# A two-layer cross-attention kernel on eight cores: loads in a new order, the bias rows as two loads, v behind k1, and a new order of instructions and PSUM banks

## The chip, the cores and the metric

The kernel runs on the eight cores of one Trainium2 chip, one batch element on each core, with no exchange between them. The time is that of the device for the slowest core, in microseconds (us), as the median of several runs. TensorE (PE) has 2.4 and 1.2 GHz as its two clock levels. The other engines are VectorE (DVE), ScalarE (ACT), GpSimd (POOL) and SyncE (SP), which issues the loads.

## The reference

Per batch element, `x` is 112 x 256, the context `y` 375 x 256, all in float32. The first layer is a self-attention with 16 heads of 16, then a cross-attention to `y`, and a feed-forward part beside them that reads the layer's input; the second layer is a single-head cross-attention with a mask.

```python
x1 = layernorm(x, ln1);  q, k, v = split(x1 @ sa_wqkv)          # 16 heads
sa = softmax(mask(q @ k.T / 16)) @ v
res = x + sa @ sa_wproj + sa_bproj
k2, v2 = split(layernorm(y, ln2) @ ed_wkv);  q2 = layernorm(res, ln2) @ ed_wq
res = res + softmax(q2 @ k2.T / 16) @ v2 @ ed_wproj + ed_bproj
res = res + relu(layernorm(x, ln3) @ ff_w1 + ff_b1) @ ff_w2 + ff_b2
# second layer
q1 = res @ Wq.T + bq;  k1 = y @ Wk.T + bk;  v1 = y @ Wv.T + bv
out = softmax(where(mask == 0, -1e9, q1 @ k1.T)) @ v1 + res
```

## The kernel before

Everything is in one pass with no loop: each step handles one tile of up to 128 partitions, and each engine has a program of its own, kept together by semaphores. The order of steps on PE, ACT and DVE is written by hand in three tables (`PE_ORDER`, `ACT_ORDER`, `DVE_ORDER`, lines 46 to 76). An engine works its table strictly in order; a step that stands in the ACT or the DVE table is evicted by that engine. In `PE_ORDER` the number behind `@` is the PSUM bank, of eight; a step waits until the tile that used its bank before has been evicted (`emptied`, through `into` and `after`). POOL has a fixed program (lines 298 to 338), SP issues the loads in the order of lines 276 to 292 on one queue, and ACT issues two small ones (`cols`, the packed vectors of gains and biases, and `pad`).

The steps that the change and the prediction touch:

- `warm` and `sa_hide`: 512-column matmuls of zeros at the start. `warm` keeps PE at work; `sa_hide` clears a bank for the self-attention scores, and `sa_m` then copies the additive mask `hide` into it.
- `cols`: PE transposes the packed vectors, DVE copies them to `chan`. ACT waits for that before its first step (line 356).
- `x_hat`, `x_T`: `x` is normalised by DVE, transposed by PE in two chunks; each chunk is evicted twice, as `x1T` (for q, k, v) and `x3T` (for the feed-forward part `ffn_up`).
- `q`, `k`, `sa_s`: projections, then the self-attention scores of all heads, added to the masks in four banks (line 719). `sa_s` waits for all four masks and, in two halves, for q 0 and k 0, then q 1 and k 1.
- `sa_max`, `sa_sub`, `sa_exp`, `sa_t`, `sa_pv`, `sa_R`, `sa_half`, `sa_proj`: softmax, transposed probabilities, product with `v`, projection. `ln2_stats` adds `xb` (which POOL makes of `x` and the bias row, line 332) and normalises; `ln2_T` transposes, `q2` projects.
- `k1` is the second layer's key projection from `yT` and `wkT` (line 804), `v` the first layer's value projection (line 713). `y_stats`, `yhat`, `y_T` normalise and transpose the context for `k2` and `v2`.
- `x_s`, `x_max`, `x_exp`, `x_t`, `x_pv`, `x_half`, `x_proj`: the cross-attention; `pre_T` transposes the sum of the other terms. `l1_...` and `v1` are the second layer.

A name such as `w_sb` in a row stands for `w1_sb` or `w2_sb`, `wq_sb` for the three query weights, `wkv_sb` for `wkv2_sb`, since numbers in names are left out.

Of the kernel before, what the change touches and what calls it, by code (L numbers as in the profile page):

```python
# [38 lines left out]
def steps(text):  # L39
# [8 lines left out]
    warm 1 6 @0, sa_hide 2 @1, sa_hide 1 @2, warm 1 5 @4, x_T 0 @7, pad @0, x_T 1 @4, k 0 @5, q 0 @0, k 1 @7,
    q 1 @4, sa_s, v @5, k1 0 @0, k1 1 @7, sa_t 3 @4, sa_t 1 @2, ffn_up 0 @6, sa_t 2 @1, sa_t 0 @3, y_T 1 @5,
    y_T 0 @2, ffn_up 4 @4, sa_pv 0 @3, sa_pv 1, sa_pv 2 @1, sa_pv 3, ffn_up 7 @5, sa_R 0 @6, sa_R 1 @4, ffn_up 5 @7,  # L50
    ffn_up 1 @0, sa_half @6, sa_proj, ffn_up 2 @4, k2 1 @3, k2 0 @1, ln2_T 0 @0, ln2_T 1 @2, v2 0 @7, q2 0 @6,
    v2 1 @0, x_s 1 3 @2, x_s 1 0 @4, x_s 1 1 @1, x_s 1 2 @5, ffn_up 6 @6, q2 1 @3, v2 2 @7, x_s 0 1 @0, x_s 0 0 @6,
    x_s 0 3 @1, x_s 3 2 @3, ffn_up 3 @4, ffn_d 0 @5, ffn_d 1, ffn_d 2, x_s 2 3 @2, x_s 2 0 @7, x_s 2 1 @4,
    x_s 0 2 @3, ffn_d 3, ffn_d 4, ffn_d 5, x_s 3 3 @6, x_s 2 2 @1, x_s 3 1 @0, x_s 3 0 @2, x_t 1 0 @4, ffn_d 6,
    ffn_d 7, x_t 0 0 @7, x_t 0 1 @3, x_t 2 2 @1, x_t 0 2 @4, x_t 2 1 @5, x_t 2 0 @2, x_t 1 2 @0, x_t 3 0 @6,
    x_t 1 1 @3, x_t 3 1 @1, x_t 3 2 @0, pre_T 0 @2, x_R 1 @6, x_R 0 @7, x_pv 0 0 @4, x_pv 0 1, x_pv 0 2,
# [3 lines left out]
    """)  # L60
ACT_ORDER = steps("""
    x_T 0, sa_m 2, sa_m 0, sa_m 3, q 0, k 1, q 1, sa_exps 3, sa_exp 1, sa_exp 2, sa_exp 0, sa_t 1, sa_t 3, sa_t 0,
    sa_t 2, y_T 1, ffn_up 0, k1 1, sa_R 0, sa_R 1, ffn_up 1, ffn_up 5, k2 0, ffn_up 7, k2 1, v2 0, x_exp 1 1, q2 1,
    x_exp 1 0, x_exp 1 2, x_exp 1 3, v2 2, x_exp 3 2, x_exp 0 0, x_exp 0 3, x_exp 0 1, x_exp 2 3, x_exp 2 1,
    x_exp 2 0, x_exp 0 2, x_exp 2 2, x_t 1 0, x_exp 3 0, x_exp 3 1, x_exp 3 3, x_t 1 2, x_t 2 0, x_t 0 0, x_t 1 1,
    x_t 3 1, pre_T 0, q1 1, v1 0, l1_exp, v1 2, l1_t 0, l1_t 1
    """)
DVE_ORDER = steps("""
    x_stats, identb, padb, cols, x_hat, pad, x_T 1, sa_m 1, k 0, y_stats, sa_max 1, sa_max 3, sa_sub 1, sa_max 2,
    sa_max 0, sa_sub 2, sa_sub 0, v, sa_sum 1, sa_sum 0, sa_rec 0, sa_sum 2, ffn_up 4, sa_rec 1, k1 0, sa_mul 0,  # L70
    sa_mul 1, y_T 0, ln2_stats, ln2_hat, ln2_T 0, ln2_T 1, ffn_up 2, q2 0, v2 1, x_max 1 1, ffn_up 6, x_max 1 0,
    x_max 1 2, x_max 1 3, x_max 3 2, ffn_up 3, x_max 0 0, x_max 0 3, x_max 0 1, x_max 2 3, x_max 2 1, x_max 0 2,
    x_max 2 0, x_max 2 2, x_max 3 0, x_max 3 3, x_max 3 1, pre2, x_rec 0, x_t 0 1, x_t 2 2, x_rec 1, x_t 3 0,
    x_t 0 2, x_t 2 1, x_R 0, x_t 3 2, x_R 1, x_mul 0, x_mul 1, pre_T 1, r2, q1 0, l1_max, l1_rec, v1 1, l1_r2,
    l1_out 0, l1_out 1
# [33 lines left out]
def build_program(nc):  # L109
    def given(name, shape, dt=F32):  # L110
        return nc.dram_tensor(name, shape, dt, kind="ExternalInput").ap()
# [22 lines left out]
    with ExitStack() as ctx:  # L134
        def sb(name, shape, dt=F32):
            return ctx.enter_context(nc.sbuf_tensor(name, shape, dt))
# [15 lines left out]
        brow = sb("brow", [T, 2, C])  # L152
# [799 lines left out]
```

## Time and profile before

| | |
|---|---|
| median of 3 runs | 57.59 us (56.87 to 59.49) |
| the profiled execution | 57.58 us |
| its span, slowest core | 55.7 us (54.8 to 55.7 over the eight cores) |
| PE busy | 50.7 us (91%) |
| DVE, ACT, POOL busy | 34.8, 29.2, 10.7 us |
| moved by DMA | 6.49 MB, nearly all of it until 25 us |

The span goes from a core's first to its last instruction; the rest of the time lies around it. Busy shares say how long an engine was at work, not whether it could have started sooner: for that the timeline (what an engine does, and what ended its idle time) and the time from a load's issue to its landing are read.

### The profile page before, as it was taken

The numbers are of one execution on the slowest core, as the hardware profiler recorded it, in microseconds if no ns is written. First come the engines' busy times: TensorE is split into PE (matmuls) and PEld (weight loads), VectorE is DVE, ScalarE is ACT, GpSimd is POOL, SyncE is SP. The second block draws the span as 40 slices with busy tenths as digits, with TensorE's granted clock in tenths as the row PEclk, the third lists the DMA queues.
The fourth block names the chain that finished last, engine by engine and source line by source line (L and its number), as shares of the span: only waits on it lengthen the run. The fifth ranks groups of instructions, "written<-read, shape, count | busy, mean of one in ns | idle before, by whom it ended". The sixth has DMA issues, their size and how long they took to land.

```text
span 55.7 us, 1356 instructions; the slowest of 8 cores (54.8 to 55.7 us)
## 1 busy us (share of the span) xinstructions
PE 50.7 (91%) x442; PEld 36.8 (66%) x442; DVE 34.8 (62%) x101; ACT 29.2 (52%) x89; POOL 10.7 (19%) x30
## 2 busy tenths in 40 slices
...
GB/s 0 158 140 243 224 320 309 324 306 281 329 353 306 326 291 275 227 106 21 0 12 0 6 0 0 0 0 0 0 0 12 0 0 0 0 0 0 12 41 41
DMA packets 2706, 6.49 MB, mean 117 GB/s; under 512 B 320, under 2 KB 796, under 8 KB 2444
## 3 DMA queue, kind: packets, MB, share of 16 engines
...
## 4 chain that ended last, share of the span: by engine, by line
PE 50%; DMA 25%; SPq 10%; DVE 4%; issue 3%; POOL 2%; ACT 1%; DVEq 0%; POOLq 0%
DMA brow<-rows 25%; SPq L271 10%; PE banks L678 10%; PE banks L842 9%; PE banks L820 7%; PE banks L833 6%; PE banks L852 4%; PE banks L673 4%; PE banks L898 3%; PE banks L878 3%; PE banks L863 2%; PE banks L779 2%; POOL xb L332 1%; POOL rstd L309 1%; DVE rhat L593 1%
## 5 line engine op out<-in xcount | busy, mean ns | idle before, releaser
L418 ACT ACTIVATE prob<-banks,mx_x 112x375 f32<-112x375 f32 x16 | 9.0, 575 | 2.3 <-DVE mx_x L600 1.9
L600 DVE TENSOR_REDUCE mx_x<-banks 112x1 f32<-112x375 f32 x16 | 7.8, 539 | 1.8 <-PE banks L833 1.8
L673 PEld LDWEIGHTS banks<-x3T,w_sb 128*128 128x128 f32 x32 | 4.2, 191 | 1.7 <-issue 1.1
L673 PE MATMUL banks<-x3T,w_sb 128*128 128x112 f32 x32 | 5.0, 284 | 0.2 <-issue 0.2
L842 PEld LDWEIGHTS banks<-identf,prob 112*128 112x128 f32 x48 | 4.7, 141 | 0.7 <-ACT prob L418 0.5
L842 PE MATMUL banks<-identf,prob 112*128 112x112 f32 x48 | 5.0, 260 | 0.0
L691 PE MATMUL banks<-warm 128*128 128x512 bf16 x7 | 3.8, 630 | 1.2 <-DVE warm L471 1.2
L820 PE MATMUL banks<-w_sb,hT 128*112 128x256 f32 x16 | 4.0, 385 | 0.0
L576 DVE COPY prob2T<-banks 128x448 f32<-128x448 f32 x6 | 3.4, 616 | 0.4 <-PE banks L842 0.4
L328 POOL TENSOR_SCALAR yhat<-y_in,rstd,shift 128x256 f32<-128x256 f32 x3 | 3.6, 1223 | 0.1
L309 POOL TENSOR_TENSOR rstd<-veps,half 112x1 f32<-112x1 f32 (+1 forms) x3 | 2.0, 670 | 8.3 <-DVE veps L465 8.3
L833 PE MATMUL banks<-k2T,qT_x 32*112 32x375 f32 x32 | 3.6, 518 | 0.0
L418 ACT ACTIVATION_READ_ACCUMULATOR prob<-banks,mx_x 112x1 f32 x16 | 3.3, 204 | 0.0
L820 PEld LDWEIGHTS banks<-w_sb,hT 128*112 128x112 f32 x16 | 2.6, 177 | 0.9 <-issue 0.5
L678 PE MATMUL banks<-wkv_sb,xsT 128*128 128x256 f32 x12 | 3.2, 388 | 0.0
L421 ACT COPY prob2T<-banks 128x448 f32<-128x448 f32 x6 | 2.8, 551 | 0.6 <-PE banks L842 0.6
L678 PE MATMUL banks<-wvT_sb,yT_sb 128*128 128x256 f32 x12 | 2.9, 381 | 0.0
L673 PE MATMUL banks<-yT_sb,wkT_sb 128*128 128x375 f32 x8 | 2.8, 487 | 0.2 <-DMA wkT_sb<-wkT 0.2
L373 ACT ACTIVATE k2T<-banks,keep 128x375 f32<-128x375 f32 x2 | 1.2, 578 | 3.3 <-PE banks L673 3.3
L436 ACT ACTIVATE q1T<-banks,chan 128x112 f32<-128x112 f32 x1 | 0.4, 353 | 4.6 <-PE banks L673 4.6
L673 PE MATMUL banks<-xsT,wkv_sb 128*128 128x375 f32 x8 | 2.7, 480 | 0.0
L852 PE MATMUL banks<-prob2T,v2z 128*32 128x112 f32 x96 | 2.5, 260 | 0.0
...
## 6 DMA issues: line engine op xcount, KB each, us to landing
w_sb<-w SPq DMA_DIRECT2D x2, 1024.0 KB, 13.9
wq_sb<-wq SPq DMA_DIRECT2D x3, 256.0 KB, 11.2
wproj_sb<-wproj SPq DMA_DIRECT2D x2, 256.0 KB, 13.9
wkv_sb<-wkv SPq DMA_DIRECT2D x1, 512.0 KB, 13.3
y_in<-y SPq DMA_DIRECT2D x1, 384.0 KB, 6.3
yT_sb<-yT SPq DMA_DIRECT2D x1, 384.0 KB, 7.6
wk_sb<-wk SPq DMA_DIRECT2D x1, 256.0 KB, 3.0
wv_sb<-wv SPq DMA_DIRECT2D x1, 256.0 KB, 6.9
```

Of the source, the lines that this page charges most:

```text
L271: sp.dma_start(dst, src).then_inc(loaded[name], 16)
L328: pool.tensor_scalar(yhat[:, j, :], y_in[:, j, :], rstd[:, 2 + j:3 + j], shift[:, j:j + 1], ALU.mult, ALU.subtract).then_inc(yhat_set, 1)
L418: act.activation(prob2[:, h, 0:J], tile(t)[0:T, 0:J], ACT.Exp, bias=mx["x"][:, h:h + 1], accum_out=sums["x"][:, h:h + 1]).then_inc(emptied ...
L576: dve.tensor_copy(prob2T[:, n, r, :, :], tile(s)[:, 0:NR * T].rearrange("p (q t) -> p q t", q=NR))\
L600: dve.tensor_reduce(mx["x"][:, h:h + 1], tile(f"x_s {n} {r}")[0:T, 0:J], AX.X, ALU.max, negate=True)\
L673: last = mm(t, wt[:, c, c0:c0 + P], rhs[:, c, :], start=(c == 0), stop=(c == CC - 1))
L678: last = mm(t, src[c], wt[:, c, c0:c0 + width], start=(c == 0), stop=(c == CC - 1))
L691: mm(banks[:, b, :], warm[:, 0:P], warm[:, :], start=True, stop=True)
L820: last = mm(of_bank("ffn_d 0")[0:T, 0:C], hT[:, n, :], w2[:, n, :], start=(n == 0), stop=(n == FC - 1))
L833: mm(of_bank(s)[0:T, 0:J], qT["x"][rows_r, c, :], k2T[rows_r, b, c, :], start=True, stop=True)\
L842: last = tr(t[:, T * i:T * i + T], prob2[:, h, P * r:P * r + P], identf[0:T, 0:T])
L852: last = mm(t[W * i:W * i + W, 0:T], v2z[:, r, b, P * c + W * i:P * c + W * i + W], prob2T[:, n, r, i, :], start=(b == r == 0), stop=(b == ...
```

## The change

The loads on SP's queue get a new order: `y` goes from fourth to second place, `wq` and `wk` change places behind it, `wkT` and `yT` come ahead of `wv`; behind `w1` the order is `mask`, `wkv2`, `wproj`, the two bias rows, `w2`, `wq2`, and the last three as before. The two bias rows, so far one broadcast load of 512 columns (`rows`, 224 KB in SBUF), become two of 256 (`bv`, then `bproj`), each with its own buffer and semaphore. The three tables of steps are written anew: with other banks, another share of evictions between ACT and DVE, six `warm` matmuls instead of seven, `v` behind `k1`. No arithmetic changes.

```diff
 PE_ORDER = steps("""
-    warm 1 3 @0, warm 1 4 @1, warm 1 2 @2, sa_hide 0 @3, warm 1 1 @4, cols @5, sa_hide 3 @6, warm 1 7 @7,
...
+    sa_hide 3 @0, warm 1 7 @1, warm 1 4 @2, warm 1 3 @3, cols @4, sa_hide 2 @5, warm 1 5 @6, sa_hide 0 @7,
...
-    rows = given("rows", [1, 2 * C])
+    bproj_d = given("bproj", [1, C])
+    bv_d = given("bv", [1, C])
...
             load("x", x_in[:, :], x)
+            load_weight("y", y_in, y)
+            load_weight("wq", wq, wq_d)
             load_weight("wk", wk, wk_d)
-            load_weight("wq", wq, wq_d)
-            load_weight("y", y_in, y)
+            load_weight("wkT", wkT, wkT_d)
+            load_weight("yT", yT, yT_d)
             load_weight("wv", wv, wv_d)
-            load_weight("yT", yT, yT_d)
-            load_weight("wkT", wkT, wkT_d)
             load_weight("w1", w1, w1_d)
+            load("mask", mk_in[:, :], mask)
+            load_weight("wkv2", wkv2, wkv2_d)
+            load_weight("wproj", wproj, wproj_d)
+            load("bv", bv[:, :], bv_d.to_broadcast([T, C]))
+            load("bproj", bproj[:, :], bproj_d.to_broadcast([T, C]))
+            load_weight("w2", w2, w2_d)
             load_weight("wq2", wq2, wq2_d)
-            load_weight("wproj", wproj, wproj_d)
-            load_weight("wkv2", wkv2, wkv2_d)
-            load("rows", brow[:, :, :].rearrange("p n c -> p (n c)"), rows.to_broadcast([T, 2 * C]))
-            load_weight("w2", w2, w2_d)
-            load("mask", mk_in[:, :], mask)
             load_weight("wvT", wvT, wvT_d)
...
-            pool.wait_ge(loaded["rows"], 16)
-            pool.tensor_tensor(xb[:, :], x_in[:, :], brow[:, 0, :], ALU.add).then_inc(xb_set, 1)
+            pool.wait_ge(loaded["bproj"], 16)
+            pool.tensor_tensor(xb[:, :], x_in[:, :], bproj[:, :], ALU.add).then_inc(xb_set, 1)
...
-                    dve.wait_ge(loaded["rows"], 16)
-                    dve.tensor_tensor(r2b[:, :], tile(s)[0:T, 0:C], brow[:, 1, :], ALU.add).then_inc(emptied[BANK[s]], 1)
+                    dve.wait_ge(loaded["bv"], 16)
+                    dve.tensor_tensor(r2b[:, :], tile(s)[0:T, 0:C], bv[:, :], ALU.add).then_inc(emptied[BANK[s]], 1)
```

What stands where now, at the three places of which the prediction speaks. The line numbers of the changed kernel are two higher here. First DVE, from the statistics of `x` on, before:

```order
L465 TENSOR_SCALAR veps<-mv 112x1
L485 CAST identb<-identf 128x128
L487 TENSOR_REDUCE keep<-identf 128x1 x2
L493 MEMSET onesb 1x112
L495 TENSOR_SCALAR padb<-padu 1x112
L491 COPY chan<-banks 128x28
L481 TENSOR_SCALAR xhat<-x_in,mv,rstd 112x256
L508 TENSOR_TENSOR hide<-banks,causal 112x112
L469 TENSOR_SCALAR x1T<-banks,chan 128x112
L469 TENSOR_SCALAR x3T<-banks,chan 128x112
L500 CAST banks<-hide 112x448
```

The same place of DVE's program with the change:

```order
L467 TENSOR_SCALAR veps<-mv 112x1
L483 TENSOR_SCALAR xhat<-x_in,mv,rstd 112x256
L495 MEMSET onesb 1x112
L497 TENSOR_SCALAR padb<-padu 1x112
L487 CAST identb<-identf 128x128
L489 TENSOR_REDUCE keep<-identf 128x1 x2
L510 TENSOR_TENSOR hide<-banks,causal 112x112
L493 COPY chan<-banks 128x28
L460 BN_STATS stats<-y_in 128x6 x3
L464 BN_AGGR mv<-stats 128x2 x3
L467 TENSOR_SCALAR veps<-mv 128x3
L502 CAST banks<-hide 112x448
```

`xhat` moved to the front, `chan` behind `hide`, the statistics of `y` ahead of the mask copy; the two evictions of `x_T 1` left DVE. They went to ACT, whose program behind its first activation reads, before:

```order
L353 ACTIVATE x1T<-banks,chan 128x112
L353 ACTIVATE x3T<-banks,chan 128x112
L429 CAST banks<-hide 112x448 x3
L376 ACTIVATE qT_sa<-banks 128x112
L369 ACTIVATE kT_sa<-banks,keep 128x112
L370 ACTIVATE kT_sa<-banks,keep 128x112
L376 ACTIVATE qT_sa<-banks 128x112
L406 ACTIVATE prob,sums_sa<-banks,mx_sa 112x112 x4
```

ACT's program at the same place with the change:

```order
L355 ACTIVATE x1T<-banks,chan 128x112
L355 ACTIVATE x3T<-banks,chan 128x112
L355 ACTIVATE x1T<-banks,chan 128x112
L355 ACTIVATE x3T<-banks,chan 128x112
L431 CAST banks<-hide 112x448 x2
L378 ACTIVATE qT_sa<-banks 128x112
L431 CAST banks<-hide 112x448
L378 ACTIVATE qT_sa<-banks 128x112
L371 ACTIVATE kT_sa<-banks,keep 128x112
L372 ACTIVATE kT_sa<-banks,keep 128x112
L408 ACTIVATE prob,sums_sa<-banks,mx_sa 112x112 x4
```

Both chunks of `x_T` are now ACT's, and the third mask copy stands between the two q. Last PE, from the projections of q and k to the first `ffn_up`, before (`x1T,wk_sb` is k, `yT_sb,wkT_sb` k1, `identf,prob` is `sa_t`, `x3T,w_sb` is `ffn_up`):

```order
L710 MATMUL banks<-x1T,wk_sb 128x112 x2
L710 MATMUL banks<-x1T,wq_sb 128x112 x2
L710 MATMUL banks<-x1T,wk_sb 128x112 x2
L710 MATMUL banks<-x1T,wq_sb 128x112 x2
L731 MATMUL banks<-kT_sa,qT_sa 112x112 x16
L678 MATMUL banks<-wv_sb,x1T 112x256 x2
L673 MATMUL banks<-yT_sb,wkT_sb 128x375 x4
L742 MATMUL banks<-identf,prob 112x112 x8
L673 MATMUL banks<-x3T,w_sb 128x112 x2
```

The same piece of PE's program with the change:

```order
L712 MATMUL banks<-x1T,wq_sb 128x112 x4
L712 MATMUL banks<-x1T,wk_sb 128x112 x4
L733 MATMUL banks<-kT_sa,qT_sa 112x112 x16
L675 MATMUL banks<-yT_sb,wkT_sb 128x375 x4
L680 MATMUL banks<-wv_sb,x1T 112x256 x2
L744 MATMUL banks<-identf,prob 112x112 x4
L787 MATMUL banks<-identf,yhat 128x128 x3
L744 MATMUL banks<-identf,prob 112x112 x8
L675 MATMUL banks<-x3T,w_sb 128x112 x2
```

Both q now come ahead of both k, `v` (wv_sb) behind `k1`, and three `sa_t` with one `y_T` (identf,yhat) ahead of the first `ffn_up`.

## Rows read from the trace of the kernel before

**Rows 1.** Spans of the cores: last to end, and one of the quicker.

```profile
core 2: 55.7 us, clock 1.000
...
core 7: 54.9 us, clock 1.000
```

**Rows 2.** Timeline, core 2, PE: start us, us, line, what, count, [idle <- releaser].

```profile
1.19 1.46 PE L691 MATMUL banks<-warm 128*128 128x512 bf16 x3 [1.19 <-DVE warm L471]
...
7.28 0.71 PE L710 MATMUL banks<-x1T,wk_sb 128*128 128x112 f32 x4 [0.26 <-ACT x1T L353]
...
9.27 1.11 PE L731 MATMUL banks<-kT_sa,qT_sa 32*112 32x112 f32 x32
10.31 1.12 PE L678 MATMUL banks<-wv_sb,x1T 128*112 128x256 f32 x4
11.61 2.76 PE L673 MATMUL banks<-yT_sb,wkT_sb 128*128 128x375 f32 x8 [0.18 <-DMA wkT_sb<-wkT]
14.20 0.93 PE L742 MATMUL banks<-identf,prob 112*112 112x112 f32 x8
15.34 0.67 PE L673 MATMUL banks<-x3T,w_sb 128*128 128x112 f32 x4 [0.21 <-issue]
...
24.57 0.41 PE L773 MATMUL banks<-identf,rhat 112*128 112x112 f32 x2 [0.21 <-DVE rhat L593]
```

**Rows 3.** Core 2, SP's issue of wkT; loads: KB, us from issue to landing.

```profile
3.52 0.43 SPq L271 DMA_DIRECT2D wkT_sb<-wkT  x1
...
y_in<-y SPq DMA_DIRECT2D x1, 384.0 KB, 6.3
yT_sb<-yT SPq DMA_DIRECT2D x1, 384.0 KB, 7.6
...
wkT_sb<-wkT SPq DMA_DIRECT2D x1, 256.0 KB, 8.0
...
w_sb<-w SPq DMA_DIRECT2D x1, 1024.0 KB, 11.3
```

**Rows 4.** Timelines of cores 7 (PE), 6 (PE) and 3 (DVE).

```profile
15.09 0.67 PE L673 MATMUL banks<-x3T,w_sb 128*128 128x112 f32 x4 [0.20 <-issue]
...
11.37 2.76 PE L673 MATMUL banks<-yT_sb,wkT_sb 128*128 128x375 f32 x8 [0.82 <-DMA wkT_sb<-wkT]
...
12.56 2.76 PE L673 MATMUL banks<-yT_sb,wkT_sb 128*128 128x375 f32 x8 [1.57 <-DMA wkT_sb<-wkT]
...
5.46 0.41 DVE L481 TENSOR_SCALAR xhat<-x_in,mv,rstd 112x256 f32<-112x256 f32 x1
```

**Rows 5.** Timeline, core 2, DVE, from x's statistics to those of y.

```profile
4.23 0.22 DVE L485 CAST identb<-identf 128x128 bf16<-128x128 f32 x1
...
4.81 0.16 DVE L491 COPY chan<-banks 128x28 f32<-128x28 f32 x1
5.01 0.41 DVE L481 TENSOR_SCALAR xhat<-x_in,mv,rstd 112x256 f32<-112x256 f32 x1
6.88 0.28 DVE L508 TENSOR_TENSOR hide<-banks,causal 112x112 bf16<-112x112 f32 x1 [1.46 <-PE banks L700]
...
8.68 1.07 DVE L458 BATCH_NORM_STATS2 stats<-y_in 128x6 f32<-128x256 f32 x3
```

**Rows 6.** Timeline, core 2, ACT, ahead of self-attention.

```profile
6.69 0.44 ACT L353 ACTIVATE x1T<-banks,chan 128x112 f32<-128x112 f32 x1 [3.50 <-PE banks L704]
...
7.36 1.47 ACT L429 CAST banks<-hide 112x448 f32<-112x448 bf16 x3
...
9.40 0.26 ACT L376 ACTIVATE qT_sa<-banks 128x112 f32<-128x112 f32 x1
```

**Rows 7.** Chain of work that ended last, core 2: start us, us, what.

```profile
6.88 13.72 DMA brow<-rows
...
28.17 0.63 PE banks L673 x4
28.80 0.45 PE banks L779 x4
...
47.35 1.49 PE banks L878 x4
```

More of the change, by code:

```diff
@@ L46 @@
 PE_ORDER = steps("""
-    warm 1 3 @0, warm 1 4 @1, warm 1 2 @2, sa_hide 0 @3, warm 1 1 @4, cols @5, sa_hide 3 @6, warm 1 7 @7,
[L48 to L56, printed above, removed]
@@ L57 @@
-    x_pv 2 0 @5, x_pv 1 0, x_pv 2 1, x_pv 1 1, x_pv 1 2, x_pv 2 2, x_pv 3 0, x_pv 3 1, x_pv 3 2, pre_T 1 @3,
-    x_half @7, x_proj, v1 0 @1, q1 0 @2, q1 1 @0, l1_s @6, l1_r2 @4, v1 2 @5, v1 1 @3, l1_t 0 @7, l1_t 1 @2,
-    l1_out 0 @0, l1_out 1 @1
+    sa_hide 3 @0, warm 1 7 @1, warm 1 4 @2, warm 1 3 @3, cols @4, sa_hide 2 @5, warm 1 5 @6, sa_hide 0 @7,
+    sa_hide 1 @1, warm 1 1 @2, pad @3, x_T 0 @6, warm 1 2 @2, x_T 1 @2, q 0 @3, q 1 @4, k 0 @6, k 1 @2, sa_s,
+    k1 0 @3, k1 1 @4, v @2, sa_t 0 @6, y_T 0 @0, sa_t 2 @7, sa_t 1 @5, ffn_up 3 @1, y_T 1 @3, sa_t 3 @2,
@@ new lines @@
+    ffn_up 0 @7, ffn_up 7 @0, sa_R 0 @6, sa_pv 0 @1, sa_pv 2 @5, sa_pv 3, sa_pv 1, ffn_up 4 @2, sa_R 1 @3, v2 1 @6,
+    sa_half @3, sa_proj, ffn_up 1 @1, k2 1 @5, k2 0 @3, ln2_T 0 @2, ln2_T 1 @4, ffn_up 5 @5, ffn_up 2 @0, q2 0 @2,
+    v2 0 @4, x_s 1 0 @0, x_s 0 3 @3, x_s 0 2 @7, x_s 0 1 @2, q2 1 @6, ffn_d 0 @5, ffn_d 1, x_s 1 2 @4, x_s 1 1 @1,
+    x_s 3 0 @6, x_s 1 3 @0, v2 2 @7, ffn_d 2, ffn_d 3, x_s 0 0 @3, x_s 3 1 @2, x_s 2 3 @7, x_s 2 2 @0, ffn_up 6 @1,
+    x_t 1 2 @4, ffn_d 4, ffn_d 5, x_s 3 3 @6, x_s 2 0 @3, x_s 2 1 @1, x_s 3 2 @4, x_t 0 0 @0, ffn_d 6, ffn_d 7,
@@ L60 @@
+    x_t 0 1 @7, x_R 0 @2, x_t 1 0 @4, x_t 3 2 @6, x_t 0 2 @5, x_t 3 0 @3, x_t 2 0 @2, x_t 2 2 @1, pre_T 1 @0,
+    x_t 1 1 @6, x_t 3 1 @5, pre_T 0 @2, x_t 2 1 @4, x_R 1 @7, x_pv 0 0 @6, x_pv 0 1, x_pv 0 2, x_pv 2 0 @1,
+    x_pv 2 1, x_pv 2 2, x_pv 1 0, x_pv 1 1, x_pv 1 2, x_pv 3 0, x_pv 3 1, x_pv 3 2, x_half @7, x_proj, v1 1 @4,
+    q1 0 @0, q1 1 @5, l1_s @3, v1 2 @6, v1 0 @2, l1_r2 @1, l1_t 0 @7, l1_t 1 @0, l1_out 0 @5, l1_out 1 @4
     """)
 ACT_ORDER = steps("""
-    x_T 0, sa_m 2, sa_m 0, sa_m 3, q 0, k 1, q 1, sa_exps 3, sa_exp 1, sa_exp 2, sa_exp 0, sa_t 1, sa_t 3, sa_t 0,
@@ L63 @@
[L63 to L66, printed above, removed]
+    x_T 0, x_T 1, sa_m 0, sa_m 3, q 0, sa_m 1, q 1, k 1, sa_exps 3, sa_exp 0, sa_exp 2, sa_exp 1, v, sa_t 2, y_T 0,
```

26 lines of the change are left out of this document (16 added, 10 removed).

## Prediction, made before the changed kernel ran

> **What bounds the kernel now.** I read the spans of all cores first, then TensorE's timeline, the loads, and DVE and ACT ahead of self-attention. The reader is to see one engine, TensorE (PE), that hardly rests once it has data, and a front part in which loads decide when it can start.
>
> The time is that of the slowest core. Cores 2 and 7 differ by 0.8 us [rows 1], the size of effect to look for here. The profiled execution took 57.58 us, 1.88 us more than its span of 55.7 us; it stands at the median of the three runs, 57.59 us.
>
> On core 2, PE goes from warm-up to q and k (7.28), the self-attention scores (9.27), v (10.31) and k1 (11.61, after waiting for wkT), to the first transposed probabilities at 14.20 [rows 2]. Then it waits 0.21 us, and ffn_up 0 starts at 15.34. The row names no releaser, but w1 is issued just behind wkT, at about 4.0, and takes 11.3 us: it lands at 15.3 [rows 3]. From there to the LayerNorm transposes at 24.57 [rows 2] PE has work all the way. So the front is set by landings until about 15.3, and the rest by the amount of PE work.
>
> Other cores say the same. Core 7 waits 0.82 us for wkT, yet starts ffn_up at 15.09 after its 0.20 us wait, and ends at 54.9 [rows 1, 4]. Core 6 gets wkT late, has PE idle for 1.57 us, starts k1 at 12.56, and is with core 2 the slowest. An arrival at ffn_up near 15.1 means a span of about 54.9.
>
> **The change part by part.**
>
> *The new load order.* Landings follow the volume issued ahead. The old y, fourth, 1008 KB in all with x (112), wk and wq (256 each), was issued at about 2.1 and lands at 8.4; yT (1648 KB in all) lands near 10.6, wkT (1904 KB) at 11.5 [rows 3]. The new order puts y at 496 KB, wq at 752, wk at 1008, wkT at 1264, yT at 1648, wv at 1904. By the same volumes wk comes at 8.4, yT at 10.6, wv at 11.5, and w1 (2928 KB) stays at 15.3. So k1 can start from 10.6 instead of 11.5, a gain of 0.9, if PE is ready; wk is late by what y was.
>
> *PE ahead of the scores.* Before, the row of identb to chan lies ahead of xhat on DVE: 4.23 to 4.97, about 0.74 us, and costs nothing, since xhat is only computed at 5.01 to 5.42 [rows 5]. Now the same instructions, and the 0.28 us hide as well, stand behind xhat and ahead of chan. So chan is ready at 5.42 + 0.74 + 0.28 = about 6.4. ACT's first x1T needs chan; in before it starts at 6.69 and issues one eviction each 0.33 us (two, then the masks at 7.36) [rows 6]. Now ACT has four evictions, as DVE's two come over: 6.45 + 4 x 0.34 = 7.8. Then two mask copies (1.47 us for three: 0.98), q 0 (0.16, an estimate from its 0.26 us row, which overlaps its neighbours), the third mask (0.49): 9.45. The scores need all masks, so their first half starts at 9.5. q 1 and the two k evictions, about 0.6 by the 0.26 us row, end at 10.1; the second half, 0.55 of the 1.11 us [rows 2], at 10.7. In before the scores were done when v started, 10.31.
>
> DVE is the other gate: y's statistics (1.07 us [rows 5], and the aggregation) from 6.4 and a mask lie inside the wait for wk at 8.4, for y itself is expected between x and that, well before 6.4. q 0 and q 1 run in the meantime; k 0 ends near 8.9 and DVE's two k rows, 0.6, at 9.5: no later than ACT.
>
> *v behind k1.* PE is ready for k1 at 10.7, yT is there at 10.6: no wait to speak of on either side. This bounds a gain: k1 cannot start earlier than yT. k1 (11.61 to 14.20, 2.59) ends at 13.3 and v (1.0) at 14.3, where core 2 before had both done at 14.20 [rows 2]. DVE's seven score instructions (four maxima, three subtractions) and the three exps take as long as before, so PE can do sa_t 0 and sa_t 2 (0.93 us for two [rows 2]) until 15.15 or so; y_T 0, whose operand POOL now makes earlier, stands between them. It is work that before does later, so I leave it out of the comparison. w1 at 15.3 is then first needed by ffn_up 3, two steps later: the 0.21 us wait goes. What v covered has gone too: before, PE had v to do while wkT was under way; if yT is late now, nothing is left in front of it.
>
> So the arrival at the old ffn_up point is 15.15 against 15.34 on core 2 and 15.09 on core 7: a gain of 0.2 on the one, a loss of 0.05 on the other.
>
> *Rows as two loads.* The old broadcast lands at 20.6 (13.72 us from its issue [rows 7]); POOL then adds it, and PE waits 0.21 us at 24.57 for what follows from it. bproj now ends at 4084 KB instead of 4176, about 0.4 earlier; the residual is needed when sa_proj ends, near 21.3. The 0.21 us go. The extra SP issue (0.43 us, as wkT's) has five loads behind it, all issued over 10 us before they are used: free. If this cover were gone, each of them would be 0.4 us late.
>
> *The orders and banks from 15 us on.* The same PE instructions stand in another order. Between the old ffn_up point and ln2_T there is one ffn_up less and one v2 more; it comes back later. By walking the new rows with their banks I find two waits: sa_pv 3 for ACT's copy of sa_t 3, about 0.2, and x_s 2 1 for DVE's ffn_up 6, about 0.2. Against them, pre_T 1 no longer stands between x_pv and x_half, about 0.15, and two waits above go. I take this part at zero; from below it could be -1.2 (third rival), from above +0.4.
>
> **The sum.** Core 2: 55.7 - 0.2 (arrival) - 0.2 (bias) = 55.3 us. A core like 7 stays at 54.95. The slowest core now is one whose x lands late: core 3 computes xhat 0.45 later than core 2 (5.46 against 5.01 [rows 4, 5]), which before cost nothing, as w1 held everyone. Now the whole chain from xhat to the scores moves with it: 54.95 + 0.45 = 55.4. Both ways give 55.3 to 55.4, and since x need not be so late on any core I take 55.2: with the 1.88 us around it 57.1 us, 0.8% below the profiled 57.58. Bounds of the front: yT's landing allows 0.05 less; k1 as late as core 6's gives 1.0 more.
>
> **The rivals.**
>
> *Slower: a late load with no cover.* If yT, wkT or wk lands late on one of eight cores, PE stands idle, with v behind it. At core 6's 12.56 for k1, v ends at 12.56 + 2.59 + 1.0 = 16.2, where 14.3 is forecast: +1.9 on 54.9 is 56.8, and 58.7 us. It counts as slower from k1 at about 12.6. For it: core 6 shows such a landing [rows 4]. Against: what was late there was the last of 1904 KB; yT ends 256 KB sooner.
>
> *Clock: warm-up is shorter.* PE begins with 512-column matmuls; three take 1.46 us [rows 2], about 0.43 each from start to start, which is the 1.2 GHz level, though the granted clock is listed as 1.00. Before x_T there are now 9 of them instead of 11, and after the fourth PE waits for cols. If the rise to 2.4 GHz came only behind the scores, q and k (7.28 to 9.27, 1.99 us) would take twice as long, of which the wait for wk hides some 0.8: +1.2 us, about 58.4 us. Against: q, k and the scores themselves keep PE busy.
> The Trainium skill, "TensorE: Matmul & The Clock Gate", section "What's actually happening", has the clock throttled by default and released by activity. By that rule removing warm-up work speaks against this change; the slow first rows agree, and no row here shows a rise held back.
>
> *Faster: hidden waits go.* A busy PE can hide waits. Four ffn_up or other rows right behind an x_s take 0.63 us (28.17) where the same shape takes 0.45 (28.80), and the l1 scores take 1.49 for half of what k1 does in 2.59, 0.2 too much [rows 2, 7]. With some 4 x 0.18 + 0.2 + 0.2 = 1.1 us of them gone the time would be 56.0 us. Against: the new order also switches from x_s to other shapes four times, and l1_s still waits for q1.
>
> *Nothing changes:* PE's work is the same, and the arrival is set by w1 as before: 57.6 us.
>
> **How the numbers follow.** Forecast and no change 0.60 (0.45 and 0.15), the late load 0.14, the clock 0.08, hidden waits 0.18. About 2% is what a measurement of this kernel tells from no change: 56.44 to 58.74 around 57.59. Faster by more: the third rival and a little of the forecast, 0.2; slower by more: most of the late load and part of the clock, 0.15; within, 0.65. The range from 56.0 (hidden waits) to 58.5 (clock and the mild part of late loads) leaves out about 0.2.
>
> **What would show it.** Right: k1 starts at 10.6 to 11.1 on every core with v behind it, no wait for wkT or w1, the scores start near 9.5 released by ACT's mask, ln2_T waits for nothing but PE, and the cores differ by x's landing. Wrong: k1 released by a DMA after 11.5; q or k released by wk after 9; an engine wait over 0.3 us between 15 and 50 us; 512-column spacing still 0.43 us past 8 us.

## The result and the profile after

| | before | changed |
|---|---|---|
| median (lowest to highest), side by side | 57.48 us (56.87 to 59.49), 4 runs | 59.68 us (59.23 to 59.79), 4 runs |
| the profiled execution | 57.58 us | 59.79 us |
| its span, slowest core (quickest) | 55.7 us (54.8) | 57.9 us (55.1) |
| PE busy on the slowest core | 50.7 us (91%) | 51.2 us (88%) |

The ratio is 1.040, with a 95% interval of 1.030 to 1.051: slower, where 57.1 us was forecast, and outside its range of 56.0 to 58.5. Ratios here compare undisturbed executions only, so they can differ from those of the medians.

The spans, against [rows 1]:

```profile
core 0: 55.4 us, clock 1.000
...
core 2: 57.0 us, clock 1.000
core 3: 57.7 us, clock 1.000
...
core 6: 57.9 us, clock 1.000
```

Three cores end at 55.1 to 55.6, near the 55.2 that was forecast, though no quicker than the cores of the kernel before (54.8 to 55.7); five end at 56.7 to 57.9. Core 0 shows the plan at work. PE's timeline there, in columns as [rows 2]:

```profile
6.93 1.50 PE L712 MATMUL banks<-x1T,wq_sb 128*128 128x112 f32 x8 [0.21 <-ACT x1T L355]
8.27 1.06 PE L712 MATMUL banks<-x1T,wk_sb 128*128 128x112 f32 x8
9.64 1.16 PE L733 MATMUL banks<-kT_sa,qT_sa 32*112 32x112 f32 x32 [0.31 <-DVE kT_sa L525]
10.73 2.79 PE L675 MATMUL banks<-yT_sb,wkT_sb 128*128 128x375 f32 x8
...
15.88 0.61 PE L675 MATMUL banks<-x3T,w_sb 128*128 128x112 f32 x4
...
24.37 0.36 PE L775 MATMUL banks<-identf,rhat 112*128 112x112 f32 x2
...
25.57 0.61 PE L781 MATMUL banks<-xqT,wq_sb 128*128 128x112 f32 x4
```

What went wrong elsewhere has two places. The first is in front of k1. Core 2 at the same place:

```profile
7.01 2.20 PE L712 MATMUL banks<-x1T,wq_sb 128*128 128x112 f32 x8
9.01 1.91 PE L712 MATMUL banks<-x1T,wk_sb 128*128 128x112 f32 x8
10.85 0.66 PE L733 MATMUL banks<-kT_sa,qT_sa 32*112 32x112 f32 x16
...
12.29 2.79 PE L675 MATMUL banks<-yT_sb,wkT_sb 128*128 128x375 f32 x8
```

The second place is at ln2_T and q2. Core 6 has its clock up in time (k1 at 11.40), but is the slowest:

```profile
25.68 0.45 PE L775 MATMUL banks<-identf,rhat 112*128 112x112 f32 x2 [0.47 <-DVE rhat L595]
...
28.03 0.67 PE L781 MATMUL banks<-xqT,wq_sb 128*128 128x112 f32 x4 [0.84 <-issue]
```

Behind the first wait stands the bias row. In POOL's timeline of core 6:

```profile
22.27 0.73 POOL L334 TENSOR_TENSOR xb<-x_in,bproj_sb 112x256 f32<-112x256 f32 x1 [8.77 <-DMA bproj_sb<-bproj]
```

and its load in the chain of work, which answers to [rows 7]:

```profile
7.43 14.70 DMA bproj_sb<-bproj
22.27 0.74 POOL xb L334
23.10 0.44 DVE res L590
```

bproj lands at 22.1 on core 6, at 21.1 to 22.1 on cores 1, 2, 4 and 6, and at 18.8 to 19.6 on the others. Behind the second wait stands wq2. These are its issue on core 6, then its KB and time from issue to landing there:

```profile
8.69 0.45 SPq L272 DMA_DIRECT2D wq_sb<-wq  x1
...
wq_sb<-wq SPq DMA_DIRECT2D x1, 256.0 KB, 19.3
```

It lands at 8.69 + 19.3 = 28.0; on core 0 it takes 15.0, and lands at 23.4. PE's row says "issue" as releaser, and q2 starts as wq2 lands. Core 6 loses 0.67 us against core 0 until k1 (PE's transpose of `cols` starts at 3.71 there, after a wait of 0.63 us, and at 3.04 on core 0), 0.64 more until ln2_T and 1.15 more until q2: 2.46 us, and its span is 2.5 longer.

### The profile page after: what moved, and what is told of

Read it like the earlier page. It is cut to its first block, busy times and chain, and to the rows that moved or that the text cites. A ratio compares the mean times of both kernels' runs of the same rounds, so it can differ in the third digit from the quotient of the medians.

```text
span 57.9 us, 1354 instructions; the slowest of 8 cores (55.1 to 57.9 us)
## 1 busy us (share of the span) xinstructions
PE 51.2 (88%) x441; PEld 37.0 (64%) x441; DVE 34.1 (59%) x99; ACT 29.9 (52%) x91; POOL 10.7 (19%) x30
## 4 chain that ended last, share of the span: by engine, by line
PE 49%; DMA 25%; SPq 11%; DVE 5%; issue 4%; POOL 1%; ACT 1%; DVEq 0%; POOLq 0%
DMA bproj_sb<-bproj 25%; SPq L272 11%; PE banks L844 9%; PE banks L680 8%; PE banks L822 6%; PE banks L835 6%; PE banks L675 4%; PE banks L854 4%; PE banks L900 3%; PE banks L880 3%; PE banks L781 2%; PE banks L865 2%; POOL xb L334 1%; DVE k1T L642 1%; PE banks L775 1%
## 5 line engine op out<-in xcount | busy, mean ns | idle before, releaser
L844 PE MATMUL banks<-identf,prob 112*128 112x112 f32 x48 | 5.6, 261 | 0.0
L445 ACT ACTIVATE l1p<-banks,l1neg 112x375 f32<-112x375 f32 x1 | 0.6, 573 | 7.0 <-DVE l1neg L623 7.0
L423 ACT COPY prob2T<-banks 128x448 f32<-128x448 f32 x7 | 3.5, 536 | 0.9 <-PE banks L844 0.9
L693 PE MATMUL banks<-warm 128*128 128x512 bf16 x6 | 3.4, 634 | 0.0
L722 PE MATMUL banks<-warm 128*128 128x512 bf16 x4 | 2.3, 621 | 1.2 <-DVE warm L473 1.2
L540 DVE TENSOR_REDUCE mx_sa<-banks 112x4 f32<-112x448 f32 x4 | 2.2, 616 | 1.4 <-PE banks L733 1.4
L355 ACT ACTIVATE x1T<-banks,chan 128x112 f32<-128x112 f32 x2 | 0.9, 444 | 3.8 <-DVE chan L493 3.8
## 6 DMA issues: line engine op xcount, KB each, us to landing
wkv_sb<-wkv SPq DMA_DIRECT2D x1, 512.0 KB, 11.6
```

The costliest lines, as they stand in the source:

```text
L423: act.copy(prob2T[:, n, r, :, :], tile(s)[:, 0:NR * T].rearrange("p (q t) -> p q t", q=NR))\
L693: mm(banks[:, b, :], warm[:, 0:P], warm[:, :], start=True, stop=True)
L844: last = tr(t[:, T * i:T * i + T], prob2[:, h, P * r:P * r + P], identf[0:T, 0:T])
```

## The experiments

They start from the changed kernel, but for cool_before, split_only, split_apart, v_behind and v_copy, which start from the kernel before.

**One_rows: the bias rows as one load again.**

```diff
-            load("bv", bv[:, :], bv_d.to_broadcast([T, C]))
-            load("bproj", bproj[:, :], bproj_d.to_broadcast([T, C]))
+            load("rows", brow[:, :, :].rearrange("p n c -> p (n c)"), rows.to_broadcast([T, 2 * C]))
```

> Changed kernel, with the two bias rows loaded as one broadcast of 512 columns again, at the place of the two; all else as changed. Theory loads, split: the two 256-column broadcasts are what slows the queue on every second core (bproj at 21.1 to 22.1 us there against 18.8 to 19.6 on the others): the rows land by 20 on every core, w2 by 24 and wq2 by 25, and q2 0 waits for nothing; cores slow by clock remain, so the time falls only to about 59.3 (clock cores at 57.0 to 57.7). Theory loads, contention: the slow half of the cores is slow for another reason (two cores share what feeds them): rows still land 2 us later on half of the cores, wq2 at 26.5 to 28. Theory clock alone: no change, 59.7.

59.63 us, ratio 1.038 (1.030 to 1.047). The row's load on core 6:

```profile
6.67 0.69 SPq L270 DMA_DIRECT2D brow<-rows  x1
...
brow<-rows SPq DMA_DIRECT2D x1, 224.0 KB, 12.2
```

It lands at 18.8 to 19.7 on all eight cores, wq2 at 22.5 to 24.2, and no core waits at ln2_T or q2. So the split made the loads late. The time stays, as cores 0, 2, 3 and 4 have their clock up for good only at 11.1 to 11.6 (57.3 to 57.6; core 0 had it from 4.33 to 7.75 and lost it); the other four end at 55.3 to 55.6.

**Wq2_early: wq2 ahead of w2 again.**

```diff
+            load_weight("wq2", wq2, wq2_d)
             load_weight("w2", w2, w2_d)
-            load_weight("wq2", wq2, wq2_d)
```

> Changed kernel, with wq2 ahead of w2 on SP's queue (w2 is first needed 2 us later than wq2, and is four times its size); all else as changed. Theory loads: wq2 lands about 3 us earlier, by 24 us on every core, and the wait of q2 0 (0.84 us on core 6) goes; w2 lands as late as wq2 did, up to 28, and ffn_d 0 needs it at about 28: core 6 falls by 0.8 to 1.5 us to 56.4 to 57.1. Cores slow by clock stay at 57.0 to 57.7, so the time stays at 59 to 59.5. Theory clock alone: no change.

60.27 us, 1.037 (1.024 to 1.050). No wait at q2, wq2 lands by 23.4. bproj is still late, at 21.5 to 22.4 on cores 1, 3, 4 and 7, and ln2_T waits 0.57 for it on core 1. Cores 3, 5 and 7 had the late clock. Either edit, this one or one load for the rows, ends the wait at q2: wq2 was late by the split, and its late place had taken the reserve. It explains little of the time.

**Cols_late: PE's transpose of cols three steps later.** My first idea on the clock was PE's pause for cols (0.63 us on core 6, 0.72 on core 3) among the warm matmuls.

```diff
-    sa_hide 3 @0, warm 1 7 @1, warm 1 4 @2, warm 1 3 @3, cols @4, sa_hide 2 @5, warm 1 5 @6, sa_hide 0 @7,
-    sa_hide 1 @1, ...
+    sa_hide 3 @0, warm 1 7 @1, warm 1 4 @2, warm 1 3 @3, sa_hide 2 @5, warm 1 5 @6, sa_hide 0 @7,
+    cols @4, sa_hide 1 @1, ...
```

> Changed kernel, with the transpose of cols moved three steps later on PE (behind sa_hide 0), so that PE does not stand still ahead of it (0.6 to 0.75 us on five of the eight cores of the changed kernel). Nothing else differs. Theory clock (the pause holds back the rise of PE's clock to 2.4 GHz, which on cores 2, 3 and 4 came only at 10.8 to 12.5 us): the rise comes by about 7 us on every core and k1 starts at 10.6 to 11.4 on every core instead of up to 13.0; cores that were slow by clock alone (2, 3, 4 at 57.0 to 57.7) drop to about 55.5. Theory loads (late wq2 and bproj make the slow cores): the spans of cores with late loads (1 and 6) stay near 56.7 to 57.9, so the time stays above 58.5 whatever the clock does. If neither k1 nor the spans change, the pause is not what holds the clock.

59.43 us, 1.031 (1.022 to 1.041): the idea fell. The pause is gone, and the clock of core 0 rises early, at 4.04; then it falls again. Stretches of core 0; columns: us from:to, length, busy us (instructions) of PE, PEld, DVE, ACT and POOL, granted clock, DMA share, GB/s:

```profile
4.10:7.40 3.30, 2.34 (x12) 1.20 (x12) 2.71 (x15) 1.40 (x5) 0.45 (x1) 1.00 0.83 223
7.60:10.70 3.10, 3.10 (x21) 2.90 (x24) 1.02 (x3) 1.95 (x7) 2.91 (x4) 0.50 1.05 297
11.00:13.00 2.00, 2.00 (x28) 1.38 (x21) 1.22 (x3) 0.00 (x0) 1.50 (x2) 1.00 0.96 333
```

and what PE did in front of the fall:

```profile
5.24 0.25 PE L702 MATMUL banks<-padb,onesb 1*112 1x112 bf16 x1 [0.26 <-DVE padb L497]
...
6.76 1.80 PE L712 MATMUL banks<-x1T,wq_sb 128*128 128x112 f32 x8 [0.70 <-DMA wq_sb<-wq]
```

The clock is at 0.50 from 7.6 to 10.7, while most of q and all of k run. A faster PE is done with its warm matmuls sooner and then idles, for 0.26 and 0.70 us. That such pauses are the cause is not shown: core 5 of the changed kernel has its clock up at 4.41, idles for 0.26 and 0.82 us, and keeps it. On cores 3, 4 and 5 of this run the clock is simply late, on 4 and 5 by the record at 12.88 and 13.64. The next idea was that PE lacks work between 4 and 9 us.

**Three_mended: the three edits above together.**

> Changed kernel, with all three edits: cols later on PE, the rows as one load, wq2 ahead of w2. If clock and late loads together are the whole loss, every core comes to 55.0 to 55.6 us as the undisturbed cores 0, 5 and 7 of the changed kernel did (55.1 to 55.6), and the time to 57.1 (the forecast). If something else in the new orders costs time, cores stay above 56 with k1 before 11.4 and q2 0 without a wait.

59.78 us, 1.037 (1.028 to 1.046). Rows by 19.3 everywhere, no wait for a load behind 20 us, and yet six cores have the late clock, with k1 at 12.0 to 13.3. The late clock is most of what is left: cores 1, 4 and 5 end 1.4 to 2.1 us behind core 7 (55.3), whose clock is early. The two slowest, 2 and 3 (57.8 and 57.9), besides wait 0.64 and 0.79 us for wq in front of q. One late core of eight is enough.

**Warm_fill: five more matmuls of zeros between the loads.**

```diff
-    sa_hide 1 @1, warm 1 1 @2, pad @3, x_T 0 @6, warm 1 2 @2, x_T 1 @2, q 0 @3, q 1 @4, k 0 @6, k 1 @2, sa_s,
+    sa_hide 1 @1, warm 2 1 @2, pad @3, x_T 0 @6, warm 2 2 @2, x_T 1 @2, warm 1 8 @4, q 0 @3, q 1 @4, k 0 @6,
+    warm 2 9 @2, k 1 @2, sa_s,
```

> The changed kernel with five more 512-column matmuls of zeros on PE between 4.9 and 9 us: one ahead of the pad tile, one more between the two x_T, one ahead of q, two ahead of the last k. Clock theory (the new order leaves PE too little to do between the loads, so that the clock is not raised or falls back until k1): the granted clock rises by about 7 us on every core and stays, q and k take 1.2 and 1.1 us again, k1 starts by 11.3 on all cores (10.7 to 13.0 in the changed kernel), the slowest core is one with a late bias row or wq2, span 56 to 57.9. Load theory (clock only a bystander): k1 earlier, but the slowest span stays near 57.9 on the cores whose loads are late. If the clock depends on something other than PE's work here, late rises at 10.8 to 13 us remain and each extra matmul at 0.43 us is paid, span 58 to 59.

59.08 us, 1.027 (1.022 to 1.033). Every recorded rise comes by 7.6 and holds, and every core's k takes its short time. k1 starts at 10.96 to 12.59, later than expected where cols is late, since the matmuls behind it then run at 1.2 GHz and are paid. Core 2 now loses mostly by loads; it starts k1 at 10.96, waits for wq2 at q2, and would without that end near 56, an estimate from its span of 57.0 and this row:

```profile
26.99 0.67 PE L782 MATMUL banks<-xqT,wq_sb 128*128 128x112 f32 x4 [0.94 <-issue]
```

**Warm_rows: the same, with one row load and wq2 early.**

> The same five matmuls, and the bias rows as one load of 512 columns again, and wq2 ahead of w2. If the clock and the late loads together are the whole loss: clock up by 7 us on all cores, rows landing by 19.7, wq2 by 23.4, no wait over 0.2 us at ln2_T or q2, all spans 55.3 to 56, time 57.2 to 57.9, level with the kernel before. If a third cause sits in the orders behind 25 us, spans stay over 56.5 with the front in order.

58.88 us, 1.024 (1.016 to 1.032). The loads' waits are gone. The spans of 55.8 to 57.4 follow k1 (11.15 to 12.75): what is left is the price of the fill and, on some cores, of the wait for cols in front of it. Core 6 pauses 0.59 us for cols and has its clock up only at 9.51, so five matmuls do not raise it in time on every core.

**Warm_cols and warm_all: the loads mended, cols later, and three or five matmuls added.**

```diff
-    ... warm 1 1 @2, pad @3, x_T 0 @6, warm 1 2 @2, x_T 1 @2, q 0 @3, q 1 @4, k 0 @6, k 1 @2, sa_s,
+    ... warm 2 1 @2, pad @3, x_T 0 @6, warm 1 2 @2, x_T 1 @2, warm 1 8 @4, q 0 @3, q 1 @4, k 0 @6,
+    warm 1 9 @2, k 1 @2, sa_s,
```

(warm_cols; warm_all has two matmuls in `warm 2 2` and `warm 2 9`. The move of cols is that of cols_late, three steps; the expectations say four.)

> The changed kernel with one load for the rows, wq2 ahead of w2, cols transposed four steps later, and three more matmuls of zeros on PE in place of five (one ahead of pad, one ahead of q, one ahead of the last k). With the wait for cols no longer in front of the warm matmuls their price should go: k1 at 10.7 to 11.5 on all cores, clock up by 7.7 us and held, no wait for loads behind 20 us, spans 55.2 to 56.2, time 57.1 to 58.1, level with the kernel before. If three matmuls are too few, some cores rise only at 10 to 13 us and end at 57 or more.

59.13 us, 1.032 (1.024 to 1.040). Seven cores end at 55.3 to 56.2. Core 5 rises at 10.58 and ends at 57.3: three matmuls were too few for one core, and the metric takes the slowest.

> The changed kernel with both suspected causes taken away as far as it goes: one load for the rows, wq2 ahead of w2, cols transposed four steps later, and five more matmuls of zeros on PE (as in the first of these runs, one ahead of pad, one between the two x_T, one ahead of q, two ahead of the last k). If the clock and the late loads are the whole loss, all eight cores have the clock up by 8 us and k1 at 10.9 to 11.8, spans 55.5 to 56.5 (the five matmuls cost 0.3 to 0.7), time 57.5 to 58.4, within 1.5% of the kernel before. If a third cause is left, spans over 57 stay without a late clock and without a wait for a load, and the timeline of those cores names it.

The clock is up by 7.1 on the six cores that have a record of it, k takes its short time on all eight, k1 starts at 10.92 to 11.71, and the spans lie between these:

```profile
core 0: 55.7 us, clock 1.000
...
core 3: 55.6 us, clock 1.000
core 4: 56.4 us, clock 1.000
...
core 6: 56.4 us, clock 1.000
...
```

The profiled execution took 58.30 us, the median of four was 58.78 (58.25 to 59.31), against 57.35 before; no interval came of these few. In this execution no core is over 56.4. From the start of k1 to the end every core takes 44.6 to 44.8 us, as core 0 of the changed kernel does (55.4 - 10.73 = 44.7), so what is left of the loss lies ahead of k1, where the five matmuls stand, and no third cause shows behind it. Two of the four executions had a core at 57.4, and no trace tells why. It is still no faster than the kernel before.

**Cool_before: the kernel before with two warm matmuls fewer (nine ahead of x_T).**

```diff
-    warm 1 6 @0, sa_hide 2 @1, sa_hide 1 @2, warm 1 5 @4, x_T 0 @7, ...
+    sa_hide 2 @1, sa_hide 1 @2, x_T 0 @7, ...
```

> The kernel before with two of its 512-column warm matmuls left out (the last two single ones ahead of x_T, so nine stand there in place of eleven); nothing else is changed. Clock theory: with PE less at work early, the rise comes only at 10 to 13 us on some cores (4.3 to 6.9 in the kernel before); there the scores are done 1 to 2 us later, of which the wait for wkT at 11.4 covers nothing since v and k1 follow; span 56.5 to 57.5, time 58.5 to 59.5. Rival (warm matmuls do not matter, the change's orders do): rises as before, span 54.8 to 55.7, time 57.5.

Ratio 1.0005 (0.995 to 1.006). Half of the theory held: on cores 0, 1, 4 and 7 the clock is late, and the scores start at 10.0 to 10.3 instead of 8.0 to 8.7 on the others. The time didn't move. Core 1:

```profile
8.40 1.06 PE L710 MATMUL banks<-x1T,wk_sb 128*128 128x112 f32 x4
9.26 1.06 PE L710 MATMUL banks<-x1T,wq_sb 128*128 128x112 f32 x4
10.25 1.12 PE L731 MATMUL banks<-kT_sa,qT_sa 32*112 32x112 f32 x32
11.29 1.12 PE L678 MATMUL banks<-wv_sb,x1T 128*112 128x256 f32 x4
12.25 2.68 PE L673 MATMUL banks<-yT_sb,wkT_sb 128*128 128x375 f32 x8
...
15.54 0.61 PE L673 MATMUL banks<-x3T,w_sb 128*128 128x112 f32 x4
```

Four k or q matmuls take 1.06 us instead of 0.71 [rows 2], and 1.7 us are lost until the scores. At ffn_up little of that is left: it starts at 15.29 to 15.56 on the four late cores and at 14.59 to 15.50 on the others, for w1 lands at 14.3 to 15.5 over the eight, and in front of k1 the others wait 0.34 to 1.26 us for wkT, which the late four come too late to do. The four late cores end at 55.1 to 55.4, the others at 54.3 to 55.2. So in the old order landings cover most of a late clock, and what is left does not reach the slowest core. In the new one nothing covers it: ln2_T stands 13.64 us behind the start of k1 on core 0 (24.37 - 10.73) and on core 2 (25.93 - 12.29) alike.

**Split_only and split_apart: two row loads in the kernel before, in succession, or with bv last of the queue.**

```diff
-            load("rows", brow[:, :, :].rearrange("p n c -> p (n c)"), rows.to_broadcast([T, 2 * C]))
+            load("bv", bv[:, :], bv_d.to_broadcast([T, C]))
+            load("bproj", bproj[:, :], bproj_d.to_broadcast([T, C]))
```

> The kernel before with its broadcast load of 512 columns as two of 256, at the same place of the queue, ahead of w2 and mask. Theory: the two loads are what comes late, so one core of each pair has its second row at 21 us or later (18.9 to 20.6 before, as one load) and w2 behind it later too; wq2 is far ahead of them and not touched. ln2_T then waits up to about 0.5 us on those cores: time 57.6 to 58.3. Rival (the rows come late in the changed kernel because of what stands around them in the queue): both rows land by 20.6 on all cores, time 57.3 to 57.6.

61.18 us, 1.064 (1.056 to 1.072), worse than the whole change. bproj lands at 21.9 to 23.0 on cores 1, 3, 4 and 6 and at 19.3 to 20.0 on the rest. Its time to landing on core 2, then on core 3, and core 3's PE at ln2_T:

```profile
bproj_sb<-bproj SPq DMA_DIRECT2D x1, 112.0 KB, 12.0
```

```profile
bproj_sb<-bproj SPq DMA_DIRECT2D x1, 112.0 KB, 15.4
```

```profile
26.98 0.56 PE L776 MATMUL banks<-identf,rhat 112*128 112x112 f32 x2 [2.46 <-DVE rhat L596]
```

The wait of 2.46 us is not all. Three stretches of core 3:

```profile
22.00:27.00 5.00, 2.54 (x9) 1.22 (x8) 1.65 (x5) 2.21 (x5) 2.02 (x5) 1.00 0.81 280
27.20:30.30 3.10, 3.10 (x11) 2.68 (x11) 0.99 (x4) 0.43 (x2) 0.76 (x1) 0.50 0.03 11
31.00:34.00 3.00, 3.00 (x23) 1.86 (x21) 2.26 (x7) 1.20 (x4) 0.00 (x0) 1.00 0.02 5
```

Behind the idle time the clock falls to 0.50 until 30.5. Core 3 is 2.73 us behind core 2 at ln2_T (26.98 against 24.25) and 4.4 at the end (59.6 against 55.2). The late load costs a second time, through the clock. Core 4, which waits 2.37 us, has the same fall; cores 1 and 6, which wait 1.58 and 1.99 us, have none and end at 56.9 and 57.5.

> The kernel before with two broadcast loads of 256 columns, but bproj alone at the old place of the rows, and bv last of the queue. It tells apart why the second row is late in the kernel with both in succession. Theory A (two broadcasts behind one another: 224 packets that all read the same source row where there were 112): bproj lands by 20.5 on all cores, no wait over 0.3 us at ln2_T, spans 54.5 to 55.7, time 57.0 to 57.6. Theory B (any broadcast in packets of 1 KB is slow on one core of each pair): bproj still lands at 20.5 to 21.5 on one core of each pair, ln2_T waits 0.5 to 1.5 us there, time 58 to 59.5.

Ratio 1.006 (1.002 to 1.011). bproj lands at 20.2 to 20.8 on cores 1, 3, 5 and 6 and at 18.6 to 19.4 on the others, and ln2_T waits up to 0.31 us. Both theories have a part: one core of each pair (0 and 1, 2 and 3, and so on) is still later, by 1.0 to 1.9 us, but the 2.5 to 3.2 us of split_only, which cost the time, need two such loads in succession.

**V_behind and v_copy: yT and wkT ahead of wv, v behind k1, nothing else.**

```diff
+            load_weight("yT", yT, yT_d)
+            load_weight("wkT", wkT, wkT_d)
             load_weight("wv", wv, wv_d)
-            load_weight("yT", yT, yT_d)
-            load_weight("wkT", wkT, wkT_d)
...
-    q 1 @4, sa_s, v @5, k1 0 @0, k1 1 @7, sa_t 3 @4, ...
+    q 1 @4, sa_s, k1 0 @0, k1 1 @7, v @5, sa_t 3 @4, ...
```

In v_behind DVE also copies v later, behind the last `sa_sum`.

> The kernel before with one idea of the change alone: yT and wkT ahead of wv in the queue, and v behind k1 on PE (its copy moved behind the last exp sum on DVE); tables, warm matmuls and the one load of 512 columns are otherwise as before. If the new order of loads and v are harmless and what cost the time is elsewhere (clock, split rows): k1 starts at 10.6 to 11.0 on all cores, v ends by 14.3, ffn_up 0 still at 14.7 to 15.4 for w1, spans 54.7 to 55.5, time 57.0 to 57.6, faster or level. If v behind k1 itself costs time (nothing left in front of yT, v's copy late): ffn_up 0 after 15.5, time over 58.

Ratio 1.020 (1.011 to 1.029). On cores 0 to 5 of the trace k1 starts at 10.6 to 11.6, ffn_up at 15.15 to 15.84 as before, and then comes a wait of my own making, as y_T 1 uses v's bank. Core 2:

```profile
17.90 0.87 PE L785 MATMUL banks<-identf,yhat 128*128 128x128 f32 x6 [1.07 <-DVE vz L629]
```

> The kernel before with yT and wkT ahead of wv and v behind k1 on PE, and every table otherwise as before: DVE copies v behind the last subtraction again and not behind the exp sums. In the run with the copy three steps later y_T 1 waited 1.07 us for it, since v's bank is y_T's. If that wait was the whole loss there: y_T 1 waits under 0.3 us, ln2_T comes at 23.9 to 24.9, as in the kernel before, spans 54.6 to 55.6, time 56.9 to 57.5, level or up to 0.7% faster, since k1 no longer waits up to 1.5 us for wkT on any core. If v behind k1 costs in itself on these tables (DVE then waits for v with the exp sums behind it): ln2_T at 25 or later, time over 58.

Ratio 1.0005 (0.996 to 1.005), spans 54.6 to 55.2 in the profiled execution. With the copy in its old place the wait is gone. Core 4:

```profile
11.03 2.76 PE L673 MATMUL banks<-yT_sb,wkT_sb 128*128 128x375 f32 x8 [0.83 <-DMA wkT_sb<-wkT]
...
15.30 0.67 PE L673 MATMUL banks<-x3T,w_sb 128*128 128x112 f32 x4
```

k1 starts at 10.1 to 11.0, up to 1.5 us sooner than in the kernel before [rows 4], and it brings nothing: ffn_up is held by w1, as the prediction's first part says. So v behind k1 and these loads are harmless by themselves. No kernel of this study beats the one before beyond the measurement.

## Why the prediction was wrong, step by step

- *What bounds the kernel: right.* v_copy and cool_before show both sides of it: until about 15.3 neither an earlier k1 nor, for the most part, later scores move the time.
- *The new load order: right up to w1.* wk landed at 7.7 to 8.4 (forecast 8.4), yT at 9.8 to 10.7 (10.6), w1 at 14.5 to 15.2 (15.3).
- *PE ahead of the scores: near in its times, in part by luck, and wrong in its clock.* These are core 0's `hide` and `chan` on DVE and ACT's two chunks of x_T, which answer to [rows 5, 6]:

```profile
5.94 0.27 DVE L510 TENSOR_TENSOR hide<-banks,causal 112x112 bf16<-112x112 f32 x1 [0.34 <-PE banks L702]
6.13 0.18 DVE L493 COPY chan<-banks 128x28 f32<-128x28 f32 x1
```

```profile
6.34 0.44 ACT L355 ACTIVATE x1T<-banks,chan 128x112 f32<-128x112 f32 x1 [3.15 <-DVE chan L493]
...
7.68 1.01 ACT L431 CAST banks<-hide 112x448 f32<-112x448 bf16 x2
...
8.76 0.56 ACT L431 CAST banks<-hide 112x448 f32<-112x448 bf16 x1
```

  chan is ready at 6.31 (forecast 6.4), the scores start at 9.64 (9.5), k1 at 10.73 (10.7). But the forecast had chan follow from x and DVE's own work. DVE was done with that at 5.60 and waited 0.34 us for PE's `pad`, which stands behind the matmuls of zeros and `cols`; that the two came out alike is luck. From chan on, the chain ran as worked out, though the scores' last releaser was DVE's kT_sa and not ACT's mask, at little difference in time. And q and k were priced at their durations in the kernel before, so at 2.4 GHz, on all cores. Three of eight had 1.2 GHz there, which costs 1.5 us.
- *Late x: wrong in its cause and under-sized.* Core 3's q starts at 7.69, core 0's at 6.93: 0.76 where 0.45 was taken. x lands later there by as much, but what PE waited for was `cols`, which is transposed one 512-column matmul sooner now. First core 0, then core 3:

```profile
3.04 0.28 PE L698 MATMUL banks<-identf,cols_in 28*128 28x28 f32 x1
```

```profile
3.80 0.28 PE L698 MATMUL banks<-identf,cols_in 28*128 28x28 f32 x1 [0.72 <-DMA cols_in<-cols]
...
7.69 2.20 PE L712 MATMUL banks<-x1T,wq_sb 128*128 128x112 f32 x8
```

  From there to q, PE has no pause on core 3; DVE's padb, which stands behind xhat and so hangs on x, is ready at 5.98, and PE comes to it at 6.25. The prediction names the wait for cols under its clock rival and gives it no price.
- *Rows as two loads: the first step that failed (the second is the clock, below).* bproj was to land about 0.4 earlier than the old row's 20.6, so at 20.2, and landed at 22.1 at worst; and "free" was wrong for the loads behind. wq2, which went from ninth to fifteenth place, got no term of its own; it costs core 6 1.15 us. At the same late place it lands at 22.5 to 24.2 behind one load (one_rows), in time, so the term that is missing is the split's.
- *The later orders taken at zero: right, as far as core 0 shows.* From q2 to the end core 0 took 55.4 - 25.57 = 29.8 us, before 54.9 - 25.01 = 29.9.
- *The clock rival: right in mechanism, near in size, wrong in its chance.* It got 0.08 and 1.2 us; three of eight cores lost 1.5 each. What was held against it, that q, k and the scores keep PE busy, didn't hold: q and k run at 1.2 GHz themselves, and on core 2 the rise is recorded at 10.84, as the scores begin. In the old order fewer warm matmuls make the clock late (cool_before), in the new one more of them make it early (warm_fill, though not on core 6 of warm_rows). The Trainium skill, "TensorE: Matmul & The Clock Gate", section "What's actually happening", makes the throttled clock the default and has activity release it, with a rise whose place varies from run to run. That agrees with the eight cores of one execution, of which some rose by 7.4 and others after 10.8, and with warm_fill's five matmuls of zeros, after which every recorded rise came by 7.6.
- *The late-load rival: right in kind, wrong in place.* yT, wkT and wk were in time; bproj and wq2 were not. Nor, at times, was wq, which now stands behind y and got no term: PE waits for it 0.82 us on core 5 of the changed kernel and up to 1.25 in cols_late, where cols no longer holds PE back.

On the slowest core, 55.2 was forecast. Core 6 gives 55.4 + 0.67 (cols) + 0.64 (bproj) + 1.15 (wq2) = 57.9. On core 3 it is 55.4 + 0.76 (cols) + 1.53 (clock) = 57.7. Core 6 has no late clock and core 3 no late load behind 20 us, so either cause alone makes the change slower; mending the loads leaves the clock, which is why one_rows and three_mended did not move the time.
